# One early load reordered and seven TensorE fills taken out of a fused embedding, attention and FP4 feed-forward kernel

## The edit

The load of the key and value weights (`load_wkv`) moves ahead of the first two loads of raw feed-forward weights. Seven of the 17 fills are left out: those behind units 0, 2, 3, 5, 8, 36 and 54. The ten fills of group -1 stay, and so does every other step in its order.

```diff
-    (-1, "load_text.1 load_text.2 load_text.0 load_bias load_raw.0 load_raw.1 load_wkv a_stats.1 load_text.3 "
+    (-1, "load_text.1 load_text.2 load_text.0 load_bias load_wkv load_raw.0 load_raw.1 a_stats.1 load_text.3 "
...
-    (0, "turn_x.4>7 warm.7>4 low.3 w_norm_dve.2 load_kv.1 high.2"),
-    (2, "peak.1 warm.17>6 rest.2 peak.2"),
-    (3, "warm.21>6 peak.3"),
+    (0, "turn_x.4>7 low.3 w_norm_dve.2 load_kv.1 high.2"),
+    (2, "peak.1 rest.2 peak.2"),
+    (3, "peak.3"),
...
-    (5, "peak.4 warm.6>6 invert_two.0.1 peak.5 scale_q.0.0 turn_q.1>2 scale_q.0.1 w_add_up.2 weigh.0.0.0 "
+    (5, "peak.4 invert_two.0.1 peak.5 scale_q.0.0 turn_q.1>2 scale_q.0.1 w_add_up.2 weigh.0.0.0 "
...
-    (8, "load_feed.0 peak.7 low.2 store_q.2 weigh.0.1.0 peak.8 warm.23>4 scale_q.0.2 store_parts.2 w_max.5 "
+    (8, "load_feed.0 peak.7 low.2 store_q.2 weigh.0.1.0 peak.8 scale_q.0.2 store_parts.2 w_max.5 "
...
-    (36, "warm.5>3 peak.36"),
+    (36, "peak.36"),
...
-    (54, "warm.4>4 invert_two.3.1 store_sums.2 x_scale_dve.1 scale_q.3.0"),
+    (54, "invert_two.3.1 store_sums.2 x_scale_dve.1 scale_q.3.0"),
```

## The computation

```python
def reference(x, txt, ...):
    h = tok_ref(x, W, b, cls_token, pos_embed)     # 37 patch tokens of width 256
    h = concatenate([h, txt], axis=1)              # (8, 549, 256)
    h = h + attn_ref(layernorm(h), Wq, bq, Wk, bk, Wv, bv, temperature)
    return h + ffn_ref(layernorm(h), w_gate, w_up, w_down)

def attn_ref(x, ...):                              # 16 heads of 16 rows, t = 549
    q = (x @ Wq + bq).reshape(b, h, dh, t)         # k and v likewise
    attn = softmax(einsum('bhdt,bhds->bhts', k, v) * temperature)
    return einsum('bhdt,bhts->bhds', q, attn).reshape(b, t, d)

def ffn_ref(x, w_gate, w_up, w_down):              # hidden width 704
    # fp4_linear rounds activations and weights to a scaled 8-value grid
    # in blocks of 16, and then multiplies
    gate, y = fp4_linear(x, w_gate), fp4_linear(x, w_up)
    return fp4_linear(silu(gate) * y, w_down)
```

## Baseline

| quantity | value |
|---|---|
| time, median of 3 runs (lowest to highest) | 170.68 us (169.39 to 172.89) |
| profiled execution, its own time | 171.46 us |
| its span on the slowest core (all cores) | 169.7 us (165.6 to 169.7) |
| granted TensorE clock, mean of each core | 0.948 to 0.99 |
| TensorE busy | 151.8 us (89%) |
| VectorE busy | 134.9 us (80%) |
| ScalarE busy | 92.4 us (54%) |
| GpSimd busy | 74.8 us (44%) |
| matmuls of the fills (line 949), 17 fills | 19.5 us, 136 records |

### Its profile

The page is one execution under the profiler, slowest core; times in us unless marked ns, Lnnn a source line. Parts: engine busy times, 40 slices in busy tenths (PEclk is TensorE's granted clock), DMA queues, the critical chain, the costliest instruction groups (busy, mean ns, idle before and its releaser), DMA issues.

```text
span 169.7 us, 3078 instructions; the slowest of 8 cores (165.6 to 169.7 us)
## 1 busy us (share of the span) xinstructions
PE 151.8 (89%) x946; PEld 82.1 (48%) x946; DVE 134.9 (80%) x282; ACT 92.4 (54%) x223; POOL 74.8 (44%) x132
## 2 busy tenths in 40 slices
PE   6999999889398997699787999999989989999983
PEld 6868745565233332244222523443434565557751
DVE  2375998889349899797987689898999898999931
ACT  3257122478317889797897669885651841123020
POOL 7568056563204206637031222648755739540400
PEclk9999999999959999978997599999999999999999
DMA  4993395566763384244432130010000100001011
GB/s 67 272 261 121 92 203 137 140 167 121 140 203 82 95 112 79 64 132 107 93 81 52 32 84 2 8 39 18 0 0 0 37 11 0 2 2 46 2 43 47
DMA packets 14180, 13.54 MB, mean 80 GB/s; under 512 B 2657, under 2 KB 12498, under 8 KB 14163
## 3 DMA queue, kind: packets, MB, share of 16 engines
q1 hardware_dynamic: 14163, 13.34, 33.0%
HBM read 9.96 MB, written 3.37 MB: 79 GB/s over the span
## 4 chain that ended last, share of the span: by engine, by line
PE 27%; DVE 27%; SPq 14%; issue 12%; DMA 10%; POOL 6%; ACT 3%; DVEq 0%; POOLq 0%
SPq L629 6%; PE ps L1060 6%; PE ps L1047 5%; DVE neg_max L1219 5%; DMA split_scratch<-kv_parts 5%; SPq L624 4%; PE ps L949 4%; PE ps L981 3%; DVE h L1279 3%; PE ps L1113 3%; DMA v_stack<-split_scratch 3%; PE ps L928 3%; DVE kv_rest L1161 2%; DVE h_scaled L1157 2%; DVE h_small L1142 2%
## 5 line engine op out<-in xcount | busy, mean ns | idle before, releaser
L859 ACT ACTIVATE probs<-ps,neg_max 128x549 f32<-128x549 f32 x72 | 51.3, 716 | 18.7 <-DVE neg_max L1219 17.7
L1219 DVE TENSOR_REDUCE neg_max<-ps 128x1 f32<-128x549 f32 x72 | 50.2, 718 | 11.9 <-PE ps L1047 11.2
L1047 PE MATMUL ps<-v_stack,k_stack 96*128 96x37 bf16 (+3 forms) x160 | 29.0, 295 | 9.7 <-ACT probs L859 5.1
L1060 PE MATMUL ps<-probs,q_scaled 128*32 128x293 f32 (+3 forms) x320 | 32.9, 426 | 0.6 <-POOL q_scaled L714 0.3
L1086 PE MATMUL ps<-w_gate_up_t,c_quantised_t 128*128 128x384 f32 (+7 forms) x80 | 26.6, 470 | 1.4 <-DVE h L1279 0.8
L1047 PEld LDWEIGHTS ps<-v_stack,k_stack 96*128 96x128 bf16 (+1 forms) x160 | 10.1, 102 | 32.9 <-ACT probs L859 16.0
L714 POOL TENSOR_TENSOR q_scaled<-q_t,z_inv 128x64 f32<-128x64 f32 (+1 forms) x20 | 6.4, 324 | 31.2 <-issue 13.0
L949 PE MATMUL ps<-ident 128*128 128x128 f32 x136 | 19.5, 293 | 0.0
L949 PEld LDWEIGHTS ps<-ident 128*128 128x128 f32 x136 | 17.8, 205 | 2.7 <-issue 1.5
L1086 PEld LDWEIGHTS ps<-w_gate_up_t,c_quantised_t 128*128 128x128 f32 (+3 forms) x80 | 13.0, 174 | 11.3 <-issue 5.6
L981 PE MATMUL ps<-wqkv,a_normed_t 128*112 128x512 f32 (+5 forms) x40 | 16.3, 540 | 0.0
(11 more groups left out here) (105 smaller groups left out, 221.0 us busy)
## 6 DMA issues: line engine op xcount, KB each, us to landing
w_raw<-w_rows_dram SPq DMA_DIRECT2D x4, 352.0 KB, 5.3
k_stack<-split_scratch SPq DMA_DIRECT2D x18, 68.6 KB, 3.3
v_stack<-split_scratch SPq DMA_DIRECT2D x18, 68.6 KB, 3.4
split_scratch<-kv_parts SPq DMA_DIRECT2D x3, 336.0 KB, 3.6
tok_w_t<-tok_wt_dram SPq DMA_DIRECT2D x1, 768.0 KB, 7.4
w_raw<-down_rows_dram SPq DMA_DIRECT2D x2, 352.0 KB, 4.3
attn_scratch<-sums SPq DMA_DIRECT2D x16, 34.3 KB, 1.9
wqkv<-wqkv_dram SPq DMA_DIRECT2D x1, 512.0 KB, 6.8
```

Of the source, the lines that this page charges most:

```text
L859: act.activation(pt[:, n, :], ps[:, 2 * BANK * slot_of[g]:2 * BANK * slot_of[g] + T], ACT.Exp, bias=negmax[:, qi % 2, j:j + 1], accum_out= ...
L1047: mm = pe.matmul(bank(2 * slot, rows, s0, s1, base), kstack[:, s, j, t0:t0 + rows], vstack[:, s, j, s0:s1], start=True, stop=True)
L1060: mm = pe.matmul(ps[32 * j:32 * j + 32, SUMS + s0:SUMS + s1], qs[lo:lo + k, s, c, j, :], pt[lo:lo + k, n, s0:s1], start=(c == 0), stop=(c ...
L1219: dve.tensor_reduce(negmax[:, s, j:j + 1], ps[:, 2 * BANK * slot:2 * BANK * slot + T], AX_X, ALU.max, negate=True).then_inc(max_done, 1)
```

## Timing with the edit

The edit cost 2.8% of the run time.

| | kernel before | changed kernel |
|---|---|---|
| time, median of 6 runs each (lowest to highest) | 171.78 us (169.06 to 174.8) | 175.12 us (173.29 to 178.68) |
| ratio to before, with 95% interval | 1 | 1.028 (1.018 to 1.038) |
| the same pair on a second chip | 1 | 1.016 (1.006 to 1.026) |
| span of the slowest core in the profile (all cores) | 169.7 us (165.6 to 169.7) | 171.8 us (166.1 to 171.8) |
| mean span of the eight cores in the profile | 167.3 us | 169.2 us |

The change made the kernel slower, and the time lies just above the predicted range. Executions over 1.5% slower than the fastest of their kernel are left out of the ratios; the medians hold every run.

What follows compares the result with a forecast made beforehand. Bound by first projection, SyncE queue and reloads to about 70 us, mostly TensorE from 71 to 101 us, then mostly VectorE. 170.7 + 1.2 (load) - 1.9 (fills) + 1.0 (clock) = 171.0 us, range 168.0 to 174.8 us.

Steps and rivals of the forecast that it cites:

- early fills: Five fills behind units 0 to 8, ending before 44 us: off the path, as TensorE then waits for a reload.
- late fills: Two fills behind units 36 and 54, 0.98 and 1.89 us on the chain: leaving them out counted as -1.9 us.
- the wait for the queries: Weighing behind the second late fill also needs scaled queries: one reason to count only two thirds of the fills' time.
- late start: Raw weights land about 1.8 us later, so VectorE's first bias, the first store and the reloads slip: +1.2 us.
- +1.0 us: Clock term: with less TensorE work, low stretches start earlier or last longer on some core; an estimate.
- The strongest way to a slower end: Half clock through the first head group and 6 to 8 us of later units, with late start: about 175 us; 0.17.

## Review

### Why the prediction failed, and what the loss hangs on

**The cause.** The loss comes with the load move in a kernel that has lost the fills: the load of the key and value weights, which had been in time before, now holds up the raw feed-forward weights, and the first keys and values are stored 1.7 us later. With both halves of the change the kernel took 2.8% more on one chip (ratio 1.028, 1.018 to 1.038) and 1.6% more on another (1.016, 1.006 to 1.026). With the load alone put back, and all seven fills still out, the ratio was 1.001 (0.996 to 1.006), and on another chip 1.002 (0.996 to 1.008): so the load move is needed for the loss, and that is shown. With the five early fills alone put back it was 1.006 (0.995 to 1.017). That most of the loss goes with them too is likely and not shown, as this interval reaches past the 1.6%; and the load move by itself, with all fills in, was not resolved (1.000, 0.979 to 1.021).

**The late fills were to give back 1.9 us. They gave nothing: this step of the sum failed outright.** The two fills behind units 36 and 54 (of 72 score units) stood on the chain of waits with 0.98 and 1.89 us, and two thirds of that were counted as gain. With these two alone left out the ratio was 0.998 (0.993 to 1.003). Behind unit 54 TensorE needs queries that GpSimd has scaled. In the kernel before they were ready at 96.86 us on the slowest core, shortly before the fill ended at 97.08 us, and the weighing with them began at 97.47 us; on the mean of the eight cores it began 0.6 us behind the queries. So about that much could come back there. Without the fill it began 0.05 us behind them, at 94.0 instead of 95.0 us on the mean of the cores, but at half clock: of the next 8 us 4.1 us were at 1.2 GHz instead of 0.7 us, and the exponential of unit 71 was 0.4 us later than before (124.6 against 124.2 us). In the profiles of all ten runs this half-clock time is 3.6 to 4.8 us without the fill behind unit 54 and 0.4 to 1.0 us with it. That the half clock took the gain back is a reading of these profiles, one execution of each kernel. The prediction had named the wait for the queries, but took only a third off for it.

**The late start was forecast rightly in kind and nearly in size, but through the wrong engine.** The prediction had the raw weights land 1.8 us later, VectorE's first bias slip by 1.2 us, and the first store of key and value parts with it. In the changed kernel the second maximum over raw weights began at 10.48 us instead of 8.65 us on the slowest core, and the bias at 15.01 us instead of 13.79 us, 1.2 us later. The store slipped by 1.7 us on the mean of the cores (19.5 to 21.2 us). On all eight cores the chain of the changed kernel does not pass through that bias: it goes from the maxima to GpSimd, which scales the raw weights (2.09 us) before it can scale the keys, at 16.25 us instead of 14.57 us on the slowest core. With the load put back bias and store were where they had been, 14.1 and 19.5 us on the mean. That the key and value weights had been in time before was right: their first projection began at 11.78 us before and 11.74 us after.

**The early fills were taken to be off the path. That holds for the waits and not for the clock.** With all fills out the first group of heads ended later (exponential of unit 8 at 44.9 us instead of 43.4 us), and the second group still began at 47.3 us against 47.1, when its stacks (keys and values loaded back from HBM) had landed. That much is free, as forecast. The prediction put +1.0 us on low stretches that start earlier or last longer on some core. In the changed kernel the clock fell to 1.2 GHz on all eight cores between 35 and 39 us, for 6.8 to 13.7 us, where the kernel before kept 2.4 GHz on every core until 45.8 us. On four of the eight cores the low stretch ran on to 50 us or later, through the projection of the last row tile that the third reload hangs on.

The Trainium skill, TensorE: Matmul & The Clock Gate, in the section on the HAM clock gate, has these two levels and calls the throttled one the default that activity releases. The traces agree: where the fills were gone and the units waited 1.34 and 1.96 us on ScalarE and on the reload, the granted clock was 0.54.

**What is left for the clock.** The forecast of 171.0 us lies 4.1 us under the median of 175.12 us. Of this, 1.1 us is the kernel before, which took 171.78 us over six runs and not the 170.7 us that the sum started from. 1.9 us are the late fills and 0.3 us the late start, if its 1.5 us on the bias (mean of the cores) all reached the end. About 0.8 us are left over the +1.0 us that the sum put on the clock. By the ratios the loss is 4.8 us on the first chip (2.8% of 171) and 2.7 us on the second; less 1.5 us for the late start, 3.3 and 1.2 us are left. So whether +1.0 us was too little is not settled. The strongest way to a slower end that the prediction named (half clock through the first group of heads and for 6 to 8 us of later units, with the late start, about 175 us) had a chance of 0.17. It comes close to what the profile shows: half clock from about 36 to 50 us on the slowest core, then from 67 to 84 us, longer than named, and a median of 175.1 us.

**Lost clock alone is not the price.** With all fills out and the load in its old place the mean granted clock of the cores was 0.938, as low as in the changed kernel (0.937), against 0.970 before; and the time was that of the kernel before (1.001). The same page of the Trainium skill, under Terms, prices throttled time at the share of the clock that is missing. By it, an estimate, the extra low time of that run, 2 x (0.970 - 0.938) x 168 us = 10.8 us at half clock, would cost 5.4 us. The measured cost is 0.1% (-0.4 to 0.6%), so here the measurement decides. That most of that half clock fell where TensorE waited anyway, and that the time of the fills themselves was saved, are likely reasons; no run separates them.

**Whether the two parts work on each other is not shown.** The mean span of the eight cores hangs less on a single core than the time does. Over the executions that enter the ratios it was 168.2 us with all fills out against 167.5 us before on one chip, and 167.9 against 167.2 us on another: +0.7 us both times. With the load moved and only the late fills out it was 168.1 against 167.2 us, +0.9 us. With the whole change it was 169.1 against 166.9 us, about 2.2 us more, from four and three executions. A sum of 1.6 us cannot be told from 2.2 us by so few, so the parts may simply add up. The profiles do not show a place where the parts meet either. At unit 27 the fills alone were 0.5 us late (66.5 against 66.0 us), the load move alone 1.4 us (67.4), both 1.5 us (67.5). With the load moved and only the late fills out unit 27 was on time (66.0 us), though its program is that of the load move alone up to there: no core of that one execution was at half clock in the last projection, which took 4.0 us on the mean, against 4.6 us before. With the whole change it took 5.1 us, and with the fills alone out 5.1 us as well.

**The slowest core adds its own.** The time is that of the slowest of eight cores. In the changed kernel's profile that was core 1, at a clock of 0.50 from 70 to 78 us, with unit 36 at 83.0 us where the mean of the cores has 78.1 us.

### What to carry to other kernels

A filler on the chain of waits is worth its length only if what stands behind it was ready: look for the input of the next step, and for the clock that the next step will get, before counting it as gain. Leaving out fills may not show in the time of the slowest core (ratios 1.001 and 1.002 here) and still cost something on the mean of the cores (0.7 us), so compare that mean as well, and test each half of a change by itself and on the same chip. A load moved ahead of others delays them: here 512 KB put the next two maxima back by 1.4 and 1.8 us. Follow every in-order engine that waits for them, and not only the first.

### What the runs showed of the hardware that was not expected

The same amount of half clock (mean 0.938 and 0.937 over eight cores) went with two different times, ratios of 1.001 and 1.028. And cores that run one program on data of one shape differ in where they lose the clock: in the changed kernel the first low stretch began between 35.0 and 39.4 us and lasted from 6.8 us on two cores to 13.7 us on four.
